# A two-product graph layer: scores moved from TensorE to VectorE dot products, adjacency products put one pair ahead

### What does this kernel compute?

```python
type_sum = adj @ x
attn_a = sigmoid(concat([type_sum, x], axis=1) @ Wa.T + ba)
attn_b = sigmoid(concat([type_sum, x], axis=1) @ Wb.T + bb)
h = x @ W_sa
s_left, s_right = h @ a_sa[0, :256], h @ a_sa[0, 256:]
scores = s_left[:, None] + s_right[None, :]
e = where(adj != 0, exp(-leaky_relu(scores, 0.01)), 0.0)
attn = e / (sum(e, axis=1, keepdims=True) + 1e-05)
x_a = attn @ h
x_b = adj @ (x @ W_gcnb) + b_gcnb
out = layernorm(x + sigmoid(attn_a * x_a + attn_b * x_b))
```

### What does the change do?

- The scores no longer pass through TensorE. VectorE's weighted vectors (`vecs`) are spread over all partitions once, by four transposes, and VectorE makes the scores as 32 dot products of 256 elements (`dots`). The x part of the two gates, until now two of the four columns of the score products, becomes 32 more VectorE dot products, two for each output block (`gate_dots`).
- The products of the adjacency run one pair ahead of those of the edges. Two units are transposed into one bank, and ScalarE copies both and then scales both.
- The sums are evacuated in two halves: A0 and A1 when the adjacency's products of a chunk are done, E0 and E1 a pair later. Blocks are projected at pairs 1, 2, 4, 5 of the next chunk (before at 1, 3, 5, 7).
- ScalarE splits off the high part of the first four tiles of x; 16 transposes of the identity stand ahead of the first work of TensorE; the transfers are issued in another order, that of `a_sa` from ScalarE's queue.

```diff
-LOOK = 4
-A_SLOTS = 8
+AHEAD = 2
+WARM_UP = 16
+A_SLOTS = 6
...
+        PROJECT_AT = (1, 2, 4, 5)
...
+        def adj_t(u):
+            return tp_bank[u // 2 % 2][:, :].bitcast(BF16)[:, u % 2 * ROWS:(u % 2 + 1) * ROWS]
...
         @block.sync
-            sp.dma_start(a_bc[:, :], a_sa[0, :].partition_broadcast(P)).then_inc(a_loaded, 16)
             for g in range(GROUPS):
                 load_x(g)
                 load_piece(g)
             sp.dma_start(w_raw[:, TO_G, :, 0:d], w_gcnb.rearrange("(k p) n -> p k n", p=P)).then_inc(w_gcnb_loaded, 16)
+            for col, row in ((0, wa), (1, wb)):
+                sp.dma_start(w_raw[:, TO_G, :, d + col:d + col + 1], row[0:1, 0:d].rearrange("a (k p) -> p k a", p=P),
+                             allow_slow_non_contiguous=True).then_inc(gate_w_loaded, 16)
+                sp.dma_start(gate_rows[:, col, :], row[0, d:2 * d].partition_broadcast(P)).then_inc(gate_rows_loaded, 16)
...
         @block.tensor
+            def spread_vecs():
+                pe.wait_ge(vecs_ready, 2 * KH)
+                for side in range(2):
+                    for k in range(KH):
+                        mm = nc.tensor.transpose(post_bank[0][:, side * d + k * P:side * d + (k + 1) * P],
+                                                 vecs[:, k, side:side + 1].to_broadcast([P, P]), ident_f[:, :])
+                mm.then_inc(v_rows_in_psum, 1)
...
-            transpose_x(0)
-            node_scores(0)
-            spread_s_left(0)
-            for u in range(LOOK):
-                transpose_adj(u)
-            for k in range(PAIRS):
-                c = k // CPAIRS
-                if 2 * k + LOOK < UNITS:
-                    transpose_adj(2 * k + LOOK)
-                if k in (1, 2, 4):
-                    spread_s_left((0, 1, 2, 0, 3)[k])
+            def sum_adj_pair(k):
                 sum_adj(2 * k)
                 sum_adj(2 * k + 1)
-                if 2 * k + LOOK + 1 < UNITS:
-                    transpose_adj(2 * k + LOOK + 1)
-                if k == 0:
-                    transpose_x(1)
-                if k in (1, 3):
-                    transpose_x(k // 2 + 2)
+            for _ in range(WARM_UP):
+                nc.tensor.transpose(post_bank[1][:, 0:P], ident_f[:, :], ident_f[:, :])
+            spread_vecs()
+            transpose_adj(0)
+            transpose_adj(1)
+            sum_adj_pair(0)
+            spread_s_left(0)
+            for k in range(PAIRS):
+                if k + AHEAD < PAIRS:
+                    transpose_adj(k + AHEAD)
+                if k + 1 < PAIRS:
+                    sum_adj_pair(k + 1)
                 sum_e(k)
-                if k in (0, 1, 3):
-                    node_scores((1, 2, 0, 3)[k])
+                if k in (3, 4, 6):
+                    spread_s_left((3, 4, 6).index(k) + 1)
...
         @block.scalar
+            def copy_adj(k):
+                act.wait_ge(adjT_in_psum, k + 1)
+                for u in (2 * k, 2 * k + 1):
+                    if u >= A_SLOTS:
+                        act.wait_ge(a_used, u - A_SLOTS + 1)
+                    nc.scalar.activation(a_t[:, u % A_SLOTS, :], adj_t(u), ACT.Copy).then_inc(a_ready, 1)
+            def scale_adj(k):
+                if k < CPAIRS:
+                    act.wait_ge(exps_ready, k // 2 + 1)
+                for u in (2 * k, 2 * k + 1):
+                    if u >= AQ_SLOTS:
+                        act.wait_ge(e_ready, u - AQ_SLOTS + 1)
+                    nc.scalar.activation(aq_t[:, u % AQ_SLOTS, :], adj_t(u), ACT.Copy,
+                                         scale=q_col[:, u % T:u % T + 1]).then_inc(aq_ready, 1)
...
+            def high_sums(c, first):
+                act.wait_ge(a_used if first == A0 else e_used, (c + 1) * (T if first == A0 else CPAIRS))
+                if c:
+                    act.wait_ge(proj_a_in_psum if first == A0 else proj_e_in_psum, c * BLOCKS)
+                for i in (first, first + 1):
                     nc.scalar.activation(t_hi[:, i, :], acc[i][:, :], ACT.Copy).then_inc(t_hi_ready, 1)
...
-            high_sums(LAST)
+            gates(LAST - 1, BLOCKS - 1)
+            high_e(PAIRS - 1)
+            squash(LAST * BLOCKS - 2)
+            high_sums(LAST, A0)
+            squash(LAST * BLOCKS - 1)
+            high_sums(LAST, E0)
...
         @block.vector
+            def dots(side, g):
+                if side == 0 and g == 0:
+                    dve.wait_ge(v_rows_in_psum, 1)
+                dve.wait_ge(x_loaded[g], 16)
+                for t in range(g * GROUP, (g + 1) * GROUP):
+                    if t >= GROUP:
+                        dve.wait_ge(dots_ready[side], t - GROUP + 1)
+                    nc.vector.tensor_tensor_reduce(out=products[:, t % GROUP, :], in0=x_sb[:, t, :],
+                                                   in1=post_bank[0][:, side * d:(side + 1) * d], scale=1.0,
+                                                   scalar=0.0, op0=ALU.mult, op1=ALU.add,
+                                                   accum_out=s_col[:, side, t:t + 1]).then_inc(dots_ready[side], 1)
                 ts = slice(g * GROUP, (g + 1) * GROUP)
...
+            def gate_dots(q):
...
+                for col in range(2):
...
+                    nc.vector.tensor_tensor_reduce(out=gate_products[:, col, :], in0=x_sb[:, q, :],
+                                                   in1=gate_rows[:, col, :], scale=1.0, scalar=0.0, op0=ALU.mult,
+                                                   op1=ALU.add, accum_out=gate_x[:, q % 2, col:col + 1]
+                                                   ).then_inc(gate_dots_ready, 1)
...
+            dots(0, 0)
+            dots(1, 0)
+            for k in range(PAIRS):
+                edge_weights(2 * k)
+                edge_weights(2 * k + 1)
+                if k in (0, 2, 4):
+                    dots(1, k // 2 + 1)
+                if k in (1, 3, 5):
+                    dots(0, k // 2 + 1)
+                if k >= CPAIRS and k % CPAIRS == 0:
+                    low_sums(k // CPAIRS - 1, A0)
+                if k:
                     low_e(k - 1)
+                add_to_den(k)
...
+            mix_block(LAST - 1, BLOCKS - 1)
+            low_e(PAIRS - 1)
+            low_sums(LAST, A0)
...
```

More of the change, by code:

```diff
@@ L46, in build @@
     GC = d + 2
-    AHEAD = LOOK // 2
     HI, LO = 0, 1
@@ L78, in build @@
         den_sum = sb("den_sum", [P, ROWS], F32)
-        early = sb_before("early", [P, GROUP * KH * P + 2 * d], F32)
+        early = sb_before("early", [P, 6 * d], F32)
         t_hi = sb("t_hi", [P, 4, ROWS], F32R)
@@ L83, in build @@
         w_parts = sb("w_parts", [P, 2, 2, KH, GC], F32R)
[L84 to L88, removed]
+        vecs = sb("vecs", [P, KH, 2], F32)
+        a_bc = early[:, 0:2 * d]
+        products = early[:, 2 * d:6 * d].rearrange("p (i d) -> p i d", d=d)
+        gate_rows = sb("gate_rows", [P, 2, d], F32)
+        gate_products = sb("gate_products", [P, 2, d], F32)
+        gate_x = sb("gate_x", [P, 2, 2], F32)
+        s_col = sb("s_col", [P, 2, T], F32)
+        s_clip = sb("s_clip", [P, 2, T], F32)
         p_col = sb("p_col", [P, T], F32)
@@ L134, in build @@
         vecs_ready = sem("vecs_ready")
+        v_rows_in_psum = sem("v_rows_in_psum")
         x_hi_ready = sem("x_hi_ready")
         x_lo_ready = sem("x_lo_ready")
[L137 to L140, removed]
+        dots_ready = [sem("left_dots_ready"), sem("right_dots_ready")]
+        clip_ready = [sem("left_clip_ready"), sem("right_clip_ready")]
+        gate_rows_loaded = sem("gate_rows_loaded")
+        gate_dots_ready = sem("gate_dots_ready")
         exps_ready = sem("exps_ready")
+        u_col_ready = sem("u_col_ready")
         u_ready = sem("u_ready")
@@ L181, in piece_of @@
             return u // T * GROUPS + u % T // GROUP
-        def project_pair(c, b):
-            return (c + 1) * CPAIRS + 1 + 2 * b
+        PROJECT_AT = (1, 2, 4, 5)
         def blocks_at(k):
             c, at = k // CPAIRS - 1, k % CPAIRS
-            return (c, at // 2) if 0 <= c < LAST and at % 2 == 1 else None
+            return (c, PROJECT_AT.index(at)) if 0 <= c < LAST and at in PROJECT_AT else None
         def proj_a_bank(c, b):
@@ L228, in _ @@
                 if k >= RAW_SLOTS:
[L229 to L233, removed]
+                    pair = (k - RAW_SLOTS) * GROUP // 2 + 1
+                    sp.wait_ge(adjT_in_psum, pair + 1)
+                    done = sum(1 for at in range(pair - AHEAD - 5) if blocks_at(at) is not None)
+                    while stored < done:
                         store(stored)
@@ L243, in _ @@
         def _(pe):
[L244 to L260, removed]
-                for u in range(GROUP):
[L262 to L265, removed]
@@ L270, in spread_s_left @@
+            def spread_s_left(g):
+                pe.wait_ge(clip_ready[0], g + 1)
+                if g:
+                    pe.wait_ge(w_row_ready, g)
+                for u in range(GROUP):
```

(180 more changed lines are left out.)

26 lines of the change are left out of this document (4 added, 22 removed).

### What did one profiled run look like?

How to read it: one execution, slowest core, us unless ns; L and a number is a source line. 1 busy time by engine, 2 the same in 40 slices (tenths; PEclk the granted TensorE clock), 3 DMA queues, 4 the chain that set the end, 5 groups by cost and what they waited for, 6 DMA issues and landing times.

```text
span 259.3 us, 3602 instructions
## 1 busy us (share of the span) xinstructions
PE 220.1 (85%) x1248; PEld 180.1 (69%) x1248; DVE 165.4 (64%) x288; ACT 138.2 (53%) x250; POOL 50.2 (19%) x84
## 2 busy tenths in 40 slices
PE   0669797979996999999979999999799999963910
PEld 0658686767774787878767878787678788853910
DVE  0138156562777764887788777786887778625364
ACT  1164275366567539565766475755865655313230
POOL 2799950000000000111101110101010101101042
PEclk9999989997999999999999999999999999997775
DMA  5999522040314040405140504000000000001001
GB/s 151 377 369 354 187 56 106 4 162 0 96 69 162 0 162 3 162 0 185 26 160 14 170 20 174 11 20 0 1 23 21 0 23 0 20 0 40 4 20 61
DMA packets 15090, 22.13 MB, mean 85 GB/s; under 512 B 2016, under 2 KB 6752, under 8 KB 15072
## 3 DMA queue, kind: packets, MB, share of 16 engines
q1 hardware_dynamic: 13984, 21.89, 24.8%
q10 hardware_dynamic: 1088, 0.00, 0.2%
HBM read 19.80 MB, written 2.10 MB: 84 GB/s over the span
## 4 chain that ended last, share of the span: by engine, by line
PE 70%; issue 9%; ACT 8%; DVE 5%; POOL 3%; DMA 2%; SPq 0%; POOLq 0%; DVEq 0%; ACTq 0%
PE acc L296 23%; PE acc L310 18%; PE acc L316 9%; PE post_bank L335 6%; PE tp_bank L283 5%; ACT aq_t L437 3%; DMA x_sb<-in_x_dram 2%; ACT e_hi L444 2%; DVE den_parts L553 2%; PE post_bank L263 2%; ACT a_t L432 2%; POOL y L716 2%; PE post_bank L252 2%; PE post_bank L270 1%; DVE t_lo L566 1%
## 5 line engine op out<-in xcount | busy, mean ns | idle before, releaser
L530 DVE SCALAR_TENSOR_TENSOR e_t<-w_row,p_col,aq_t 128x512 f32<-128x512 f32 x64 | 49.1, 775 | 42.4 <-ACT aq_t L437 42.3
L296 PE MATMUL acc<-a_t,x_parts 128*128 128x512 f32 x256 | 71.2, 423 | 4.9 <-DVE t_lo L566 4.9
L310 PE MATMUL acc<-e_hi,x_parts 128*128 128x512 f32 x256 | 66.7, 402 | 0.0
L432 ACT ACTIVATE a_t<-tp_bank 128x512 fp32r<-128x512 bf16 x64 | 38.4, 600 | 44.6 <-PE tp_bank L283 44.6
L296 PEld LDWEIGHTS acc<-a_t,x_parts 128*128 128x128 f32 x256 | 48.6, 201 | 15.2 <-issue 3.0
L310 PEld LDWEIGHTS acc<-e_hi,x_parts 128*128 128x128 f32 x256 | 45.9, 189 | 8.5
L437 ACT ACTIVATE aq_t<-tp_bank,q_col 128x512 f32<-128x512 bf16 x64 | 44.1, 689 | 0.0
L538 DVE TENSOR_TENSOR e_lo<-e_t,e_hi 128x1024 fp32r<-128x1024 f32 x32 | 39.9, 1246 | 5.2 <-ACT e_hi L444 5.2
L716 POOL TENSOR_TENSOR y<-x_sb,mix 128x256 f32<-128x256 f32 x16 | 12.3, 766 | 133.5 <-ACT mix L471 133.5
L316 PE MATMUL acc<-e_lo,x_parts 128*128 128x512 f32 x128 | 34.2, 389 | 0.0
L444 ACT ACTIVATE e_hi<-e_t 128x1024 fp32r<-128x1024 f32 x32 | 34.1, 1065 | 0.0
(11 more groups left out here) (79 smaller groups left out, 176.5 us busy)
## 6 DMA issues: line engine op xcount, KB each, us to landing
raw<-in_adj_dram SPq DMA_DIRECT2D x16, 1024.0 KB, 5.2
x_sb<-in_x_dram SPq DMA_DIRECT2D x4, 512.0 KB, 10.7
out_dram<-y_out SPq DMA_DIRECT2D x16, 128.0 KB, 1.7
w_raw<-in_L_gnn_W_sa_dram SPq DMA_DIRECT2D x1, 256.0 KB, 3.0
early<-in_L_gnn_a_sa_dram SPq DMA_DIRECT2D x1, 256.0 KB, 4.7
w_raw<-in_L_gnn_W_gcnb_dram SPq DMA_DIRECT2D x1, 256.0 KB, 11.0
bias_bc<-in_L_gnn_b_gcnb_dram SPq DMA_DIRECT2D x1, 128.0 KB, 8.3
vecs<-in_L_gnn_Wa_dram ACTq DMA_DIRECT2D x1, 1.0 KB, 3.2
```

The lines of the kernel that those rows point to most:

```text
L296: mm = nc.tensor.matmul(acc[A0 + h][:, :], x_parts[:, part, t, h * P:(h + 1) * P], a_t[:, u % A_SLOTS, :], start=(t == 0 and part == HI), ...
L310: nc.tensor.matmul(acc[E0 + h][:, :], x_parts[:, part, t, h * P:(h + 1) * P], e_hi[:, k % E_PAIRS, i, :], start=(t == 0 and part == HI), s ...
L432: nc.scalar.activation(a_t[:, u % A_SLOTS, :], adjT, ACT.Copy).then_inc(a_ready, 1)
L530: nc.vector.scalar_tensor_tensor(out=e_t[:, k % E_PAIRS, i, :], in0=w_row[:, c, :], scalar=p_col[:, u % T:u % T + 1], in1=aq_t[:, u % AQ_S ...
```

### How fast was the old version?

| | |
|---|---|
| time, median of 3 | 262.55 us (260.65 to 262.94) |
| the profiled execution: its time, its span | 261.21 us, 259.3 us |
| TensorE busy (products) | 220.1 us, 85% of the span |
| VectorE busy | 165.4 us, 64% |
| ScalarE busy | 138.2 us, 53% |
| GpSimd busy | 50.2 us, 19% |
| chain that ended last | PE 70%, issue 9%, ACT 8%, DVE 5% |
| its largest lines | PE acc L296 23%, PE acc L310 18%, PE acc L316 9% |
| mean granted clock of TensorE | 0.956 of full speed |

### What was predicted before the run?

The prediction took TensorE to bound the kernel and summed gains of 13 (start), 2 (middle) and 8.5 us (end) to 23.5 us, so 239 us, 8 times in 10 between 232 and 249.

### Faster or slower?

Change in run time: +2.9%.

The changed kernel takes 271.64 us, median of 4 (267.98, 270.45, 272.84 and 275.08), beside 261.60 us for the kernel before: slower, by a ratio of 1.029 with a 95% interval of 1.015 to 1.043. The trace shown here is that of the longest of the four; its middle stretch and its six waits, on which the main cause rests, come out the same in the trace of a run of 269.99 us further down (180.5 against 180.6 us, 21.1 against 21.3 us).

A forecast was written before the change was run, and what follows sets the result against it.

The forecast's parts named there:

- Middle: Middle of the kernel: with the halves apart, edge products cover most of the sums' evacuation; gain 2 us.
- 41 of 48 us, which still fits: Middle: the gates' dot products add 3.4 us per chunk to VectorE, making 41 of 48 us, which still fits.
- the wait for the sums between chunks: Middle: the sums' evacuation costs TensorE 4.9 us in three waits; a pair of edge products covers most of it.
- The strongest way to end slower: VectorE becomes the bound, each of 32 pairs costing 0.8 us more: 26 us back, 265 us; slower had chance 0.03.
- Start: Start of the kernel: first products 7 us earlier, 10 us of TensorE work gone, 4 us given back; gain 13 us.
- the 10 us of work taken off TensorE: Start: the three later groups each cost TensorE 1.50 + 1.84 us in line with the pairs; 10 us goes.
- the 4 us allowed for VectorE's dot products: Start: 24 dot products on VectorE during chunk 0 take 10 us; they and the first latencies give 4 us back.
- Tail: End of the kernel: the 6.4 us wait goes, about 2 more if the clock stays up; gain 8.5 us in the sum.
- the 6.4 us wait: End: TensorE's wait for the last sums, to be covered by gate projections following at once; gain 6.4 us.

The follow-up runs named there:

- a run of 269.99 us further down: The changed kernel with GpSimd waiting for the end of its own previous operation before each operation that splits x; 269.62 us, ratio 1.029 to the kernel before.

### Why was the prediction wrong?

The prediction was 239 us, faster; measured were 271.64 us (269.2 by the two executions that the ratio goes by) against 261.60 us, slower.

**The main cause.** All blocks are projected into the same two banks, and in the changed kernel two blocks often follow each other in neighbouring pairs. The second projection of the later block needs the bank of the earlier one, which VectorE frees (by that block's mix, the step that reads it out) only in the third pair behind its projection, and there behind the low part of e, the denominator and the gates' products. TensorE waits six times, 21.3 us in all, and runs at 1.2 GHz behind some of the waits (granted clock 0.50 to 0.55). Moving the mix to the front of VectorE's pair, with no work changed, takes the kernel from 269.2 to 249.3 us; pulling half of the neighbouring projections apart takes it to 258.1, with 11.9 us of the waits left. The middle stretch (from the first adjacency product of the second chunk to the last edge product) was 146.1 us before, 180.6 in the changed kernel, and is 152.1 with the mix in front: TensorE idles 20.7 us less there, and its same 850 products are busy 7.8 us less at the full clock.

**Middle: a gain of 2 us was predicted; it lost 30** (34.5, of which 4.5 us is work that only moved there from the start and the tail). The step that failed is the argument that VectorE, busy "41 of 48 us, which still fits", costs TensorE nothing there. The sum fits: VectorE is busy 130.0 us in the middle stretch with the waits and 129.1 us without them. But a sum of busy time says nothing of when in a pair an instruction comes. The prediction added up the busy time of the new dot products and gained on the evacuation of the sums, but gave no term to the new places of the projections, pairs 1, 2, 4, 5 in place of 1, 3, 5, 7. The kernel before had the same delay of three pairs, but two pairs from one projection to the next, and no such wait in its trace; with one pair between them the delay shows. The changed kernel with the old places was not run. What had been predicted there, the wait for the sums between chunks, did shrink, from 4.9 to 3.7 us.

**The strongest way to end slower** named VectorE as the bound, at 265 us, by 64 dot products and more waits on other engines that cost each of the 32 pairs 0.8 us. The engine and the direction were right, the mechanism was not: the loss sits in six waits and not in every pair, and it goes with the same work in another order. With the mix in front, and with gaps between GpSimd's operations at the start, leaving out all 32 dot products of the gates shortens the middle by 2.3 us, though it takes 8.7 us off VectorE's busy time there. Ahead of the mix they did lengthen the waits: leaving them out of the changed kernel shortened the six from 21.3 to 14.6 us.

**Start: 13 us predicted, 7.6 in the traced execution,** up to the first adjacency product of the second chunk. What was counted came about: the first products begin at 13.34 us (12 to 13 estimated, 19.80 before), and the transposes and score products are gone from TensorE. What the prediction did not have is that the first edge weight (two SBUF inputs) was held up by GpSimd, which splits x at that time: it took 10.1 us where others take 0.75, and came to its end just behind the first place where GpSimd waited for an operation of its own (27.6 us). In the trace with the mix in front it took 9.7 us and ended behind the same place. With such a wait put between all of GpSimd's operations on x the two first edge weights took 1.89 us together, and the second chunk began at 67.6 us and not at 73.1: less the 2.9 us of one pair's edge products, which now come behind that point, a gain of 13.2 us at the start, as predicted. How that divides into the 10 us of work taken off TensorE and the 4 us allowed for VectorE's dot products was not measured, and two traces without such waits did not show the block, so it is a loss of some executions only. The Trainium skill, page "SBUF — State Buffer", section "Who interferes with whom", says that a VectorE instruction with two SBUF inputs contends with a GpSimd instruction that reads SBUF, and that one with a single SBUF input, outside the modes that use two ports, does not. The traces agree with both: the edge weight stood for 10.1 us, while the dot products with their second input in PSUM kept 0.42 us each beside GpSimd's work. By the page's section "SBUF: two separate sides" the one that starts first keeps the ports for its whole instruction, and the other blocks; here the VectorE instruction waited through some eighteen of GpSimd's.

**Tail: 8.5 us predicted, 8.3 measured.** From the last edge product to the end the kernel before took 29.5 us (1.6 of it a projection that now comes earlier), the changed one 19.6. The gate projections follow at once, as predicted; the 6.4 us wait is gone, and the granted clock stays at 1.00 for the 8.3 us in which TensorE still works. But part of the 8.3 us is luck: while TensorE stood in the waits of the middle, VectorE got ahead. It began the gates' products of the last chunk as the last edge product ended (253.70 us); with the mix in front it began them 3.3 us after that (226.72 against 223.38), the products for the denominators waited 3.5 us, and the tail took 24.0 us, a gain of 3.9.

**What is left.** With both faults mended (the mix in front, and gaps between GpSimd's operations at the start) the kernel takes 246.01 us, 7 more than predicted. By the stretches of its trace the start gained 12.9 of the 13 us, the middle lost 1.6 instead of gaining 2, and the tail gained 3.9 of 8.5. The prediction counted the gates' dot products as free; left out, they are worth 6.5 us there, 3.8 of it in the tail.

### What carries over to other kernels?

When work on a shared buffer is moved closer together, follow the buffer, not the engine's busy share: find the instruction that frees it, the iteration in which its in-order engine comes to it, and what stands ahead of it there. The instruction that another engine waits for belongs at the front of its iteration; here that one move was worth 20 us, and 23.6 us where the start had been mended too. A wait on TensorE was paid for twice here where the clock fell behind it: eight products took up to 3.66 us and not 2.1.

### What was not expected of the hardware?

- One VectorE instruction was held up for 10.1 us by GpSimd operations that followed each other without a gap, and the next took 1.75 us. In the kernel before, the same two kinds of operations took turns: four edge weights in 4.34 us, while GpSimd's four subtractions took 4.58 us and not 2.78. With waits of GpSimd for its own previous operation, which leave a short gap, the longest of VectorE's edge weights at the start took 1.2 us, in all three traces. Why the engines take turns in one execution and not in another was not settled. The two lines of the kernel before:

```profile
17.30 4.34 DVE L530 SCALAR_TENSOR_TENSOR e_t<-w_row,p_col,aq_t 128x512 f32<-128x512 f32 x4 [2.99 <-ACT aq_t L437]
...
17.65 4.58 POOL L684 TENSOR_TENSOR x_parts<-x_sb,x_parts 128x256 fp32r<-128x256 f32 x4
```

- Behind three of the six waits the granted clock was at its 1.2 GHz level while the next eight products of 512 columns ran, which took 3.5 to 3.7 us and not 2.1; behind a fourth it was there for the rest of the projection, and the eight products took 2.4 us. The Trainium skill, page "TensorE: Matmul & The Clock Gate", part 1, gives the same two levels, 1.2 and 2.4 GHz, and the trace agrees (0.50 to 0.55 granted behind these waits, 1.00 before the one shown above and from 105.2 us on).
